# Rotation in three VectorE operations, and a last tail with four tiles in work at once

## What was changed

The rotation of a tile was six VectorE operations of 512 columns; it is now three of 1024: all columns times the cosine, the columns with the halves of each head exchanged (a reversed axis) times a sine table that carries the sign, and the sum. The sine table is twice as wide.

In the last group's tail each of the four tiles has its own PSUM tile (ps0 to ps3), and its own buffers in U1, which the keys no longer need, or xs. All four output projections go first, then the four products with Msb. The first output projection goes to ps0, which held scores, so it no longer waits for ps3. ScalarE writes the normalized h2 and the scaled and shifted last product; VectorE adds it to x1; GpSimd keeps the small operations on 128 x 1. There are 12 slots of statistics instead of 8.

```diff
-NSL = 8
+NSL = 12
...
+    sgn = np.concatenate([-sinT, sinT], axis=1)
+    sinTt = np.ascontiguousarray(sgn.reshape(NT, 128, 64).transpose(1, 0, 2).reshape(128, NT * 64))
...
-    rsc, cosb, sinb = early[:, 0:512], early[:, 512:1024], early[:, 1024:1536]
+    rsc, cosb, sinb = early[:, 0:1024], early[:, 1024:1536], early[:, 1536:2560]
...
-    psO_of = lambda qg, tc: ps3 if qg < LASTQ else (ps3, ps0, ps1, ps0)[tc]
-    psF_of = lambda qg, tc: ps3 if qg < LASTQ else (ps2, ps3, ps2, ps1)[tc]
-    def ln_tail(qg, k):
+    N14 = NT - 2
+    late = U1[:].bitcast(F32)
+    x1l = lambda n: slot(x1g, n, NX) if n < NT - 1 else late[:, 0:1024]
+    h2s_of = lambda n: slot(h2s, n, 2) if n < N14 else U1[:, 4096 + 1024 * (n - N14):5120 + 1024 * (n - N14)]
+    h2T_of = lambda n: slot(h2T, n, 2) if n < N14 else U1[:, 6144 + 1024 * (n - N14):7168 + 1024 * (n - N14)]
+    xr_of = lambda n: slot(xs, n, 2) if n < N14 else slot(xs, n, NB)
+    y4_of = lambda tc: late[:, 4096 + 1024 * tc:5120 + 1024 * tc]
+    ps_tail = lambda qg, tc: ps3 if qg < LASTQ else (ps0, ps1, ps2, ps3)[tc]
...
+    def ln_of(which, n):
+        qg, tc = n // TCQ, n % TCQ
+        if qg < LASTQ:
+            k = {2: (0, 2, 5, 8), 3: (1, 3, 6, 9), 4: (4, 7, 10, 11)}[which][tc]
+        else:
+            k = {2: (0, 1, 3, 5), 3: (2, 4, 6, 7), 4: (8, 9, 10, 11)}[which][tc]
         return NT + 12 * qg + k
-    LN2 = {0: 0, 1: 2, 2: 5, 3: 8}
-    LN3 = {0: 1, 1: 3, 2: 6, 3: 9}
-    LN4 = {0: 4, 1: 7, 2: 10, 3: 11}
...
+        n = TCQ * LASTQ
+        e.wait_ge(t_pv, NQG * NH * HS)
+        for i in range(2):
+            e.dma_start(out=xr_of(N14 + i), in_=x_t[N14 + i]).then_inc(d_xl[i], 16)
+        for tc in range(TCQ):
+            e.wait_ge(a_h2, tc + 1)
+            e.dma_start(out=h2T_of(n + tc).rearrange("p (c t) -> p c t", t=128),
+                        in_=h2s_of(n + tc).rearrange("p (c j) -> p c j", j=128),
+                        transpose=True).then_inc(d_h2L[tc], 16)
+        for tc in range(TCQ):
+            e.wait_ge(v_last, tc + 1)
+            e.dma_start(out=out_t[n + tc], in_=x1l(n + tc)).then_inc(d_out[(n + tc) % NX], 16)
...
+        def last_shift(n):
+            e.wait_ge(g_nmr, ln_of(4, n) + 1)
+            e.tensor_tensor(sl1(csum, n), sl1(nmr, ln_of(2, n)), sl1(nmr, ln_of(4, n)), ALU.add).then_inc(g_c4, 1)
         n = TCQ * LASTQ
-        after_oproj(n); after_oproj(n + 1)
-        after_ffn(n)
-        after_oproj(n + 2)
-        after_ffn(n + 1)
-        after_oproj(n + 3)
-        after_ffn(n + 2); after_ffn(n + 3)
+        for k in range(8):
+            ln_scale(NT + 12 * LASTQ + k)
+        for tc in range(TCQ):
+            ln_scale(ln_of(4, n + tc))
+            last_shift(n + tc)
...
+                if qg == LASTQ:
+                    if tc == 0:
+                        e.wait_ge(a_exp, NI)
+                    elif tc == 3:
+                        e.wait_ge(v_fin, TCQ * LASTQ)
+                elif tc == 0 and qg > 0:
                     e.wait_ge(v_fin, n)
                 elif tc == 1:
-                    e.wait_ge(a_exp, NI)
-                elif tc == 3:
-                    e.wait_ge(v_x1, n - 1)
+                    e.wait_ge(v_x1, n)
+                elif tc >= 2:
+                    e.wait_ge(v_fin, n - 1)
...
+                if tc == 3 and qg < LASTQ:
+                    e.wait_ge(v_fin, n)
+                elif qg < LASTQ:
+                    e.wait_ge(v_x1, n + 2)
+                else:
+                    e.wait_ge(v_x1, n + 1)
...
-        for tc in range(3):
+        for tc in range(TCQ):
             for m in range(16):
                 oproj_part(n + tc, m)
-        for m in range(18):
-            ffn_part(n, m)
-        for m in range(16):
-            oproj_part(n + 3, m)
-        for tc in range(1, 4):
+        for tc in range(TCQ):
             for m in range(18):
                 ffn_part(n + tc, m)
...
-            ct = cosb[:, 32 * g:32 * g + 32].rearrange("p (a b) -> p a b", a=1).to_broadcast((128, 16, 32))
-            st = sinb[:, 32 * g:32 * g + 32].rearrange("p (a b) -> p a b", a=1).to_broadcast((128, 16, 32))
-            p4 = ps_view.rearrange("p (h two j) -> p h two j", two=2, j=32)
-            o4 = out_tile.rearrange("p (h two j) -> p h two j", two=2, j=32)
-            e_in, o_in = p4[:, :, 0:1, :], p4[:, :, 1:2, :]
-            e_out, o_out = o4[:, :, 0:1, :], o4[:, :, 1:2, :]
-            sc1 = rsc[:].rearrange("p (h j) -> p h j", j=32)
-            e.tensor_tensor(sc1, o_in, st, ALU.mult)
-            e.tensor_tensor(e_out, e_in, ct, ALU.mult).then_inc(v_rs, 1)
-            e.wait_ge(v_rs, 3 * r + 1)
-            e.tensor_tensor(e_out, e_out, sc1, ALU.subtract).then_inc(v_rs, 1)
-            e.wait_ge(v_rs, 3 * r + 2)
-            e.tensor_tensor(sc1, o_in, ct, ALU.mult)
-            e.tensor_tensor(o_out, e_in, st, ALU.mult).then_inc(v_rs, 1)
-            e.wait_ge(v_rs, 3 * r + 3)
-            e.tensor_tensor(o_out, o_out, sc1, ALU.add).then_inc(done, 1)
+            ct = cosb[:, 32 * g:32 * g + 32].rearrange("p (a b) -> p a b", a=1).to_broadcast((128, 32, 32))
+            st = sinb[:, 64 * g:64 * g + 64].rearrange("p (a two b) -> p a two b", a=1, two=2)
+            x3 = ps_view.rearrange("p (h j) -> p h j", j=32)
+            o3 = out_tile.rearrange("p (h j) -> p h j", j=32)
+            x4 = ps_view.rearrange("p (h two j) -> p h two j", two=2, j=32)
+            s4 = rsc.rearrange("p (h two j) -> p h two j", two=2, j=32)
+            e.tensor_tensor(o3, x3, ct, ALU.mult)
+            e.tensor_tensor(s4, x4[:, :, ::-1, :], st.to_broadcast((128, 16, 2, 32)), ALU.mult).then_inc(v_rs, 1)
+            e.wait_ge(v_rs, r + 1)
+            e.tensor_tensor(out_tile, out_tile, rsc, ALU.add).then_inc(done, 1)
...
+        def last_stats2(tc):
+            e.wait_ge(t_op, n + tc + 1)
+            ln_stats(ln_of(2, n + tc), ps_tail(LASTQ, tc))
+        def last_residual(tc):
+            m = ln_of(2, n + tc)
+            if tc < 2:
+                e.wait_ge(d_xr[tc], 16 * (NT // 2 - 1))
+            else:
+                e.wait_ge(d_xl[tc - 2], 16)
+            if tc < 3:
+                e.wait_ge(d_out[(n + tc) % NX], 16 * ((n + tc) // NX))
+            e.wait_ge(g_rstd, m + 1)
+            e.scalar_tensor_tensor(x1l(n + tc), ps_tail(LASTQ, tc), sl1(rstd, m), xr_of(n + tc),
+                                   ALU.mult, ALU.add).then_inc(v_x1, 1)
+            e.wait_ge(v_x1, n + tc + 1)
+            ln_stats(ln_of(3, n + tc), x1l(n + tc))
+        def last_stats4(tc):
+            e.wait_ge(t_ff, n + tc + 1)
+            ln_stats(ln_of(4, n + tc), ps_tail(LASTQ, tc))
+        def last_sum(tc):
+            e.wait_ge(a_y4, tc + 1)
+            e.tensor_tensor(x1l(n + tc), x1l(n + tc), y4_of(tc), ALU.add).then_inc(v_last, 1)
+        last_stats2(0); last_stats2(1)
+        last_residual(0)
+        last_stats2(2)
+        last_residual(1)
+        last_stats2(3)
+        last_residual(2); last_residual(3)
+        last_stats4(0); last_stats4(1)
+        last_sum(0)
+        last_stats4(2)
+        last_sum(1)
+        last_stats4(3)
+        last_sum(2); last_sum(3)
...
+            m = ln_of(3, n + tc)
+            e.wait_ge(g_nmr, m + 1)
+            if tc < 2:
+                e.wait_ge(d_h2T[tc], 16 * (NT // 2 - 2))
+            e.activation(h2s_of(n + tc), x1l(n + tc), AF.Identity, bias=sl1(nmr, m),
+                         scale=sl1(rstd, m)).then_inc(a_h2, 1)
+        for tc in range(TCQ):
+            e.wait_ge(g_c4, tc + 1)
+            e.activation(y4_of(tc), ps_tail(LASTQ, tc), AF.Identity, bias=sl1(csum, n + tc),
+                         scale=sl1(rstd, ln_of(4, n + tc))).then_inc(a_y4, 1)
```

More of the change, by code:

```diff
@@ L37, in host_constants @@
     cosTt = np.ascontiguousarray(cosT.reshape(NT, 128, 32).transpose(1, 0, 2).reshape(128, NT * 32))
-    sinTt = np.ascontiguousarray(sinT.reshape(NT, 128, 32).transpose(1, 0, 2).reshape(128, NT * 32))
+    sgn = np.concatenate([-sinT, sinT], axis=1)
+    sinTt = np.ascontiguousarray(sgn.reshape(NT, 128, 64).transpose(1, 0, 2).reshape(128, NT * 64))
     ones128 = np.ones((1, 128), dtype=bfd)
@@ L76, in build @@
     bias_h = H("biasrow", [1, D])
-    cosT_h = H("cost", [128, NT * 32]); sinT_h = H("sint", [128, NT * 32])
+    cosT_h = H("cost", [128, NT * 32]); sinT_h = H("sint", [128, NT * 64])
     ones_h = H("ones128", [1, 128], BF16)
@@ L100, in build @@
     mhalf = sb("mhalf", [128, 1], F32)
+    csum = sb("csum", [128, NSL], F32)
     psA = E(nc.psum_tensor("psA", [128, 2048], F32))
@@ L114, in build @@
     d_xr = [S("d_xr0"), S("d_xr1")]
+    d_xl = [S("d_xl0"), S("d_xl1")]
     d_hT = [S(f"d_hT{i}") for i in range(NB)]
@@ L118, in build @@
     d_h2T = [S("d_h2T0"), S("d_h2T1")]
+    d_h2L = [S(f"d_h2L{i}") for i in range(TCQ)]
     d_out = [S(f"d_out{i}") for i in range(NX)]
@@ L126, in build @@
     v_rs, v_rope = S("v_rs"), S("v_rope")
-    v_rc, v_ot, v_x1, v_fin = S("v_rc"), S("v_ot"), S("v_x1"), S("v_fin")
```

(59 more changed lines are left out.)

## What the kernel has to compute

```python
# _layernorm: (x - mean) / sqrt(var + 1e-5) over the features, no weights
def attn(x):
    q = rope(x @ Wq.T); k = rope(x @ Wk.T); v = x @ Wv.T      # 16 heads of 64
    # rope: o0 = x0 * c - x1 * s;  o1 = x0 * s + x1 * c  on even/odd pairs
    att = softmax(q @ k.T / 8)                                # per head, in f32
    return (att @ v) @ Wo.T
def ffn(x):
    return real(ifft(fft(x) @ w)) + bias                      # w complex, 1024 x 1024
x = x + _layernorm(attn(_layernorm(x)))
x = x + _layernorm(ffn(_layernorm(x)))
```

## Where the time went without the edit

| | before |
|---|---|
| median of 3 runs | 943.75 us |
| profiled execution | 944.12 us |
| its span (slowest core; all 8: 935.7 to 942.2) | 942.2 us |
| TensorE busy | 826.1 us (88%) |
| ScalarE busy | 561.1 us (60%) |
| VectorE busy | 539.4 us (57%) |
| GpSimd busy | 224.6 us (24%) |
| TensorE share of the chain that ended last | 71% |
| VectorE, DMA, GpSimd share of that chain | 13%, 7%, 3% |

### One profiled run, no edit

One profiled execution on the slowest core, in us unless ns is written; L12 is line 12 of the kernel. 1 busy time (PEld: TensorE's weight loads), 2 busy tenths in 40 slices (PEclk: granted clock), 3 DMA queues, 4 the chain that ended last, 5 costly groups with the idle time before them and its releaser, 6 DMA issues.

```text
span 942.2 us, 12402 instructions; the slowest of 8 cores (935.7 to 942.2 us)
## 1 busy us (share of the span) xinstructions
PE 826.1 (88%) x3538; PEld 333.8 (35%) x3609; DVE 539.4 (57%) x592; ACT 561.1 (60%) x581; POOL 224.6 (24%) x333
## 2 busy tenths in 40 slices
PE   2866599999697999999999999999999999997742
PEld 0322144444232333334444444444444444442210
DVE  4521341588688555555756565675665666565451
ACT  0310265000002999999988988988888989883000
POOL 0024831001010000000231342232233123213354
PEclk9886599999898999999999999999999999997875
DMA  8981496837734100000111020111011110110311
GB/s 239 295 121 27 83 247 117 112 78 94 111 65 70 54 1 1 1 1 1 34 57 34 24 49 31 34 35 57 23 34 46 34 35 25 55 34 37 76 56 56
DMA packets 80805, 60.87 MB, mean 65 GB/s; under 512 B 68963, under 2 KB 69220, under 8 KB 79716
## 3 DMA queue, kind: packets, MB, share of 16 engines
q1 hardware_dynamic: 76230, 51.43, 22.4%
q0 software_dynamic: 4512, 8.65, 6.6%
HBM read 43.56 MB, written 8.39 MB: 55 GB/s over the span
## 4 chain that ended last, share of the span: by engine, by line
PE 71%; DVE 13%; DMA 7%; issue 3%; POOL 3%; ACT 1%; SPq 1%; DVEq 0%; POOLq 0%; ACTq 0%
PE psA L508 25%; PE psB L527 23%; PE psB L554 5%; PE psB L584 5%; DMA U<-hr 4%; PE psA L398 3%; PE psA L465 3%; PE psB L465 3%; DMA U<-wim 3%; DVE x1g L686 2%; DVE x1g L681 2%; DVE hr L682 2%; DVE hr L687 2%; POOL x1g L347 1%; DVE hr L689 1%
## 5 line engine op out<-in xcount | busy, mean ns | idle before, releaser
L816 ACT ACTIVATE xs<-psA 128x1024 bf16<-128x1024 f32 x512 | 508.6, 1023 | 178.9 <-PE psA L508 167.4
L508 PE MATMUL psA<-hr,U 128*128 128x512 bf16 x1003 | 300.6, 379 | 7.2 <-DVE hr L689 3.5
L527 PE MATMUL psB<-xs,U 128*128 128x512 bf16 x1005 | 301.1, 380 | 3.8 <-DVE hr L689 2.8
L715 DVE RECIPROCAL rec<-psB 64x512 f32<-64x512 f32 x64 | 214.7, 3355 | 150.3 <-PE psB L527 149.4
L527 PEld LDWEIGHTS psB<-xs,U 128*128 128x128 bf16 x1024 | 99.4, 97 | 125.3 <-issue 6.1
L508 PEld LDWEIGHTS psA<-hr,U 128*128 128x128 bf16 x1024 | 84.5, 97 | 160.0 <-issue 95.6
L465 PE MATMUL psA<-W,U 128*128 128x512 bf16 x376 | 88.4, 389 | 20.4 <-DMA U<-hr 10.8
L584 PE MATMUL psB<-Msb,hr 128*128 128x512 bf16 x234 | 78.1, 400 | 17.4 <-DMA hr<-hr 17.2
L300 POOL TENSOR_SCALAR vv<-mv 128x1 f32<-128x1 f32 x64 | 14.3, 223 | 323.5 <-DVE mv L667 322.0
L465 PE MATMUL psB<-W,U 128*128 128x512 bf16 x376 | 84.7, 379 | 2.1 <-DVE hr L689 1.7
L325 POOL COPY hr<-U 64x512 bf16<-64x512 bf16 x64 | 38.8, 607 | 198.7 <-PE psA L508 159.6
(11 more groups left out here) (97 smaller groups left out, 474.4 us busy)
## 6 DMA issues: line engine op xcount, KB each, us to landing
xs<-x SPq DMA_DIRECT2D x32, 512.0 KB, 5.0
out<-x1g SPq DMA_DIRECT2D x16, 512.0 KB, 2.6
U<-wrm SPq DMA_DIRECT2D x4, 1024.0 KB, 19.2
U<-wim SPq DMA_DIRECT2D x4, 1024.0 KB, 21.7
W<-wvt POOLq DMA_DIRECT2D x1, 2048.0 KB, 18.5
W<-wkpt POOLq DMA_DIRECT2D x1, 2048.0 KB, 17.2
W<-wqpt POOLq DMA_DIRECT2D x1, 2048.0 KB, 19.1
W<-wot POOLq DMA_DIRECT2D x1, 2048.0 KB, 21.8
```

Source lines behind the costliest of these rows:

```text
L508: ins = e.matmul(ps[:, 512 * k:512 * k + 512], U1[:, T * (h // 2) + 128 * kt:T * (h // 2) + 128 * kt + 128], qz[:, QG * (hc % NB):QG * (hc ...
L527: ins = e.matmul(pv, U2[:, o:o + 128], PT[:, 1024 * (i % NB) + 512 * k:1024 * (i % NB) + 512 * k + 512], start=(kt == 0), stop=(kt == NT - 1))
L715: e.reciprocal(rec[o:o + 64, :], pv[l:l + 64, :]).then_inc(v_rc, 1)
L816: e.activation(slot(PT, i, NB), pss_of(i), AF.Exp, scale=0.125).then_inc(a_exp, 1)
```

## Measured

Change in run time: -4.7%.

The kernel after takes 899.12 us (median of 4 runs, 896.6 to 901.02) against 943.64 us before: a ratio of 0.9528, 95% interval 0.9496 to 0.956, so 44.5 us less.

A forecast was written before the change was run, and what follows sets the result against it. VectorE sets the projections' pace before, TensorE's 3.46 us a tile after; the last tail follows its chain through VectorE, ScalarE, transpose and product. 943.75 - 9 (rotation) - 33 (tail) = about 902 us, range 890 to 916.

The forecast's parts named there:

- The price of the three operations: K and Q rotation on VectorE: three 1024-column operations should cost about 1.28 + 1.28 + 0.8 = 3.4 us a tile.
- TensorE's 3.46 us a tile as the floor: K and Q projections: TensorE's 16 products become the limit, gaining 0.38 us x 32 tiles = 12 us at most.
- The waits for transposes: K and Q projections: these waits stay and grow a little, leaving a gain of 9 us, all ahead of attention.
- The doubled sine table: Start of the kernel: the sine table of twice the width may cost 1 us.
- The tail, 33 us: After attention's last division: the end comes at 909 us against 942, 33 us less.
- some queueing: Last tail: the last product takes about 4 us with some queueing, after a transpose of 3.5, reaching 899 us.
- The strongest rival: Rotation: reversed PSUM halves read at half rate, 2.6 us not 1.28; time about 944 us (within 2%: chance 0.06).

## Looking back

### Why the prediction was right, and where its terms were off

The forecast was 902 us, as 9 us from the rotation and 33 us from the last tail; measured were 899.1 us for the whole, 14.4 us for the rotation alone (942.1 to 927.7 us) and 31.0 us for the tail alone (942.1 to 911.1 us). So the total is nearer than its terms: 5.4 us too little in one and 2 us too much in the other partly cancel. The main cause of the outcome is the tail: from the start of attention's last division to the end it fell from 84.7 to 53.5 us. The larger part of these 31.2 us comes from having four tiles in work at once: with that, and without ScalarE's passes and the early first projection, the tail measured 66.6 us, 18.1 less than before (up to 3.7 of them, an estimate, from a GpSimd pass that adds one operand and not two, 2.87 us and not 3.80).

**The price of the three operations: right.** Forecast were 1.28 + 1.28 + 0.8 = 3.4 us a tile; measured were 1.225, 1.214 and 0.695, 3.13 us, and 3.25 from tile to tile. The columns that VectorE passes over are the same as before; what went away is the fixed part of three operations and one wait between dependent ones. By the rows an operation of 512 columns took 0.692 us and one of 1024 takes 1.225: 2 x 0.692 - 1.225 = 0.16 us of fixed cost in each (an estimate from these two). The Trainium skill ("VectorE: DVE Perf Modes", on the fixed extra latency of each instruction) gives (N + 151)/0.96 ns for a float32 add, by an estimate 691 and 1224 ns here. The trace agrees although these operands come from PSUM and a bf16 table: 692 and 1225 were measured, and 680 and 1214 for the other of the two operations on PSUM.

**TensorE's 3.46 us a tile as the floor, 12 us at most and 9 with the waits: the step that was off.** It took 3.84 - 3.46 us a tile as all that could be gained and let the waits for transposes stand on top of TensorE's pace. They stand on top of VectorE's. While VectorE waited for a late transpose (the slot that the fifth tile needs came free 13.65 us after the first tile's transpose was issued, another after 17.53), TensorE went on (busy 35.00 us of the 35 from 175 to 210 us) and got tiles ahead, and VectorE then worked them off at its own 3.25 us; it waited for TensorE only 1.4 us in all. So on the slowest core 3.84 - 3.25 = 0.59 us counted, 18.9 us over 32 tiles; against that stand 1.9 us more of waits for transposes (11.1, were 9.2) and a first K tile that started 0.8 us later on this core: 16.2 us, and the last division did start 15.9 us earlier.

Where TensorE is the floor, the gain is larger, not smaller, because its pace takes the waits in. Two of the eight cores (spans of 887 us, the others 890 to 895) waited only 5.4 and 5.7 us for transposes, and on the second of them the chain of waits through both projections is TensorE alone: from the first rotation to the end of the last it took 112.6 us, against 116.0 on the slowest core and 133.2 on the slowest core before (32 x 3.46 = 110.6). With the output weight's load moved out of the projections TensorE set the pace on the slowest core too, no core's VectorE waited over 3.8 us for transposes, and the time was 891.9 us: that load, going on beside the transposes, is what kept the slower cores from it.

**The waits for transposes "stay and grow a little": right**, 9.2 to 11.1 us on the slowest cores.

**The doubled sine table, "may cost 1 us at the start": not to be seen.** The first rotation starts at 170.6 to 173.1 us on the eight cores before and 170.5 to 173.4 after, 171.7 on average in both.

**The tail, 33 us: right within 2 us.** The steps were, counted from the end of the last division: first projection at once, first residual after about 10.3 us (measured 10.8), last product finished after 37.3 us (39.1), 10 us from there to the end (10.2). VectorE's work on the residuals, which the forecast followed, ended after 25.9 us (26.2); what set the end was TensorE, whose four products ran one behind the other from 866.0 to 884.9 us. The last of them started 1.1 us after its transpose had landed (issued at 874.9 us, landed 4.6 us later), which is the forecast's "some queueing". Of the 2 us, some 1.4 are TensorE's clock: on the slowest core the first projection ran, after 2.69 us of idle time, at a granted clock of 0.73 (846 to 851 us; part of it at the lower of the two levels, 1.2 and 2.4 GHz), and the first two projections took 8.41 us. On four cores of the same execution the clock stayed at 1.00 behind the same pause, the two took 7.07 us, and the tail took 52.0 to 52.1 us, not 53.4 to 53.7. Core 3 is one of them (timeline, and busy time by stretch; the granted clock is the third number from the end):

```profile
842.75 7.07 PE L582 MATMUL psA<-W 128*128 128x512 bf16 x32 [2.69 <-DVE W L734]
...
842.70:847.90 5.20, 5.15 (x24) 2.38 (x25) 3.81 (x6) 0.00 (x0) 2.08 (x4) 1.00 0.00 0
```

Why one core loses the clock behind this pause and another does not is not shown.

The three ingredients add: with ScalarE's passes put back on GpSimd the tail was 7.5 us longer, with the first projection back behind the tile before 6.2 us longer, with both 13.1 us longer, and 18.1 us remain for the four tiles in work and the shorter pass. Before, the products with Msb stood still for 5.86, 11.30 and 6.87 us while a tile went through VectorE, GpSimd and the transpose; after, only the first waits (4.65 us), and the later tiles' passes run under the products. GpSimd's 20 us of wide passes (16 as they were put back, 1.19 + 2.87 us a tile) were mostly under the other tiles' work once four were in flight, so taking them off was worth 7.5 us, not 20.

**The strongest rival, reversed halves of PSUM at half rate: it did not happen.** The reversed operation takes 1.214 us, the straight one 1.225.

### What to carry to other kernels

When two engines share a stage and the first one also waits for something else, add those waits to the first one's pace alone, and take the longer of that sum and the second one's pace: here 32 x 3.25 + 11.1 us against 32 x 3.46. This tail, which nothing hides, was shortened most by having all its tiles in flight, and the wide passes on the slow engine cost there little more than what stood behind the last product. A load that is needed much later is better kept away from short transfers whose slots an engine waits for: moving it was worth 6 us here.

### What the runs showed of the hardware that was not expected

A reversed axis in a PSUM operand (of two halves, each a run of 32 columns) cost nothing: 1.214 us for the 1024 columns with the halves exchanged, 1.225 for those in order. The same pause of 2.69 us before TensorE's first output projection left the granted clock at 1.00 on four cores of one execution and cost the four others 1.3 to 1.7 us over the first two projections; in the kernel with the output weight loaded later it cost one core of eight 2.9 us. What decides it is not shown. GpSimd's 128 x 1 operation took 0.22 us, but 1.03 us when VectorE was adding two operands from SBUF, and then it ended with that add. Timeline of after:

```profile
882.26 1.20 DVE L807 TENSOR_TENSOR x1g<-x1g,U 128x1024 f32<-128x1024 f32 x1
...
882.51 1.03 POOL L327 TENSOR_SCALAR vv<-mv 128x1 f32<-128x1 f32 x1 [1.78 <-DVE mv L689]
```

The add ends at 883.46, GpSimd's operation at 883.54; this happens three times, and the last time it lies on the chain that ends the kernel (0.8 us). The Trainium skill ("SBUF — State Buffer", on who interferes with whom) states that a VectorE instruction with two SBUF inputs contends with a GpSimd one that reads SBUF, and that whichever issues first blocks the other for its whole length; the trace agrees, the add having started 0.25 us earlier. GpSimd's 1024-column pass that adds took 3.80 us with two per-partition operands and 2.87 with one (in the kernel with its wide passes put back). The number of operands alone does not set it: the pass that multiplies by one and adds another, and writes bf16, took 1.19 us. A transpose of one tile, 3.1 us in the median, took 17.5 us while the 2 MB weight load ran beside it.
